# One program per engine for folding, convolutions and layers, and VectorE's comparison issued ahead of the next unit's maximum

## The edit

The three programs and the layers become one block with one stream for each engine. The barriers between them are gone; semaphores count on from image to image. The loads have three semaphores instead of one, and the first image's statistics wait for that image alone. Each image has its own normalised buffer (`yins`), and the second image's statistics and normalisation stand inside the first image's stream on VectorE. TensorE's layer stream waits for the first image's normalised rows only (`CONV_ROWS[0]`); VectorE makes those of the second image beside the first layer's work. The warm-up matmuls ahead of the layers are gone. In the unit loop the comparisons of unit s stand ahead of the maximum of unit s+1.

```diff
-        xin = kv_flat[:, 0:TOK]
-        yin = kv_flat[:, TOK:2 * TOK]
         xins = (xin, kv_flat[:, 2 * TOK:3 * TOK])
+        yins = (kv_flat[:, TOK:2 * TOK], kv_flat[:, 3 * TOK:4 * TOK])
...
+        def loads_and_spills(sp):
+            for dst, src in ((bn[:], conv_bn), (const[:], constants[:, 0:2 * P]), (cwq_in, ...), (cwp_in, conv_wp), (cwkv_in, conv_wkv)):
+                sp.dma_start(dst, src).then_inc(weights_in, 16)
+            sp.dma_start(xins[0], x[0]).then_inc(x_in[0], 16)
...
+        def convolutions_dve(dve):
+            fold_variance(dve)
+            group_statistics(dve, 0)
+            fold_dve(dve)
+            group_variance(dve, 0)
+            group_normalise(dve, 0)
+            group_statistics(dve, 1)
+            conv_softmax(dve, 0)
+            conv_diagonal(dve, 0)
+            group_normalise(dve, 1)
+            for g in range(G):
+                x1_moments(dve, 0, g)
+            for g in range(G):
+                x1_rows(dve, 0, g)
+            conv_softmax(dve, 1)
+            conv_diagonal(dve, 1)
...
-                    keep_warm(ps[:, XBANK + XBANKS - 1, :], WARM[0])
+                    convolutions_pe(pe)
+                    pe.wait_ge(const_ready, CONST_READY)
                     pe.wait_ge(layer_weights_in, 16 * LATE_LOADS)
+                    pe.wait_ge(conv_normed, CONV_ROWS[0])
...
+                    convolutions_dve(dve)
+                    dve.wait_ge(const_ready, CONST_READY)
+                    x1_moments(dve, IMAGES - 1, 0)
+                    x1_rows(dve, IMAGES - 1, 0)
+                    x1_moments(dve, IMAGES - 1, 1)
+                    block_mean(0)
+                    x1_rows(dve, IMAGES - 1, 1)
+                    dve.wait_ge(conv_normed, CONV_ROWS[1])
+                    largest(0)
                     for k in range(G, GROUPS):
                         moments(dve, xa, slots_of(k), slots_of(k), R * NORMS.index(("head", k)))
-                    block_mean(0)
-                    largest(0)
...
-                        largest(s + 1)
                         if now:
                             candidates(s, 0)
                             candidates(s, 1)
+                        largest(s + 1)
...
-        for b in range(IMAGES):
-            conv_stage(b)
         layers()
```

More of the change, by code:

```diff
@@ L195, in build @@
         conv_small = conv_flat[:, BANK * 2:BANK * 2 + 2 * T * H].rearrange("p (a t h) -> p a t h", a=2, t=T)
[L198 to L309, removed]
@@ L367, in build @@
         mw2 = own_flat[:, EXPERTS * C:2 * EXPERTS * C].rearrange("p (e c) -> p e c", e=EXPERTS)
-        x_in = sem("x_in")
+        x_in = [sem(f"x{b}_in") for b in range(IMAGES)]
         gstat_ready = sem("gstat_ready")
+        gmv_ready = sem("gmv_ready")
         gsum_ready = sem("gsum_ready")
+        gmom_ready = sem("gmom_ready")
+        gsquare_ready = sem("gsquare_ready")
         gpsum_ready = sem("gpsum_ready")
@@ L382, in build @@
         ctx_ps = sem("ctx_ps")
+        krec_ready = sem("krec_ready")
         ctx_ready = sem("ctx_ready")
         q_ps = sem("q_ps")
+        q_max = sem("q_max")
         q_less = sem("q_less")
+        q_total = sem("q_total")
         q_exp = sem("q_exp")
@@ new lines, in fold_pe @@
+        def fold_pe(pe):
+            pe.wait_ge(folded, 1)
+            nc.tensor.transpose(ps[:, 2, 0:2 * DH], cwkv_in, ident[0:2 * DH, 0:2 * DH])
+            for a in range(CH):
+                nc.tensor.transpose(ps[:, 0, a * P:(a + 1) * P], cwq_in[:, a, :], ident)
+            for a in range(CH):
+                nc.tensor.transpose(ps[:, 1, a * C:(a + 1) * C], cwp_in[:, a * P:(a + 1) * P], ident)
+            pe.wait_ge(bias_parts, 1)
+            pe.wait_ge(const_ready, 1)
+            for a in range(CH):
+                nc.tensor.matmul(ps[0:BIAS_PARTS, 3, a * P:(a + 1) * P], off_parts[:, :, a], identb[:], start=True, stop=True)
+            nc.tensor.matmul(ps[0:BIAS_PARTS, 4, 0:C], off_parts[:, :, 2], identb[:], start=True, stop=True).then_inc(folded_t, 1)
@@ new lines, in fold_variance, with fold_dve, link @@
+        def fold_variance(dve):
+            dve.wait_ge(weights_in, 16 * FOLD_LOADS)
+            for lo, n, v in ((0, 2, VQ), (2, 1, VP), (3, 1, VKV)):
+                ins = nc.vector.tensor_scalar(bn_var[:, lo:lo + n], bn[:, v:v + n], BN_EPS, None, ALU.add)
+            ins.then_inc(bn_ready, 1)
+        def fold_dve(dve):
+            steps = 0
+            def link(ins):
+                nonlocal steps
+                steps += 1
+                ins.then_inc(fold_chain, 1)
+                dve.wait_ge(fold_chain, steps)
+            dve.wait_ge(bn_veps, 1)
+            for lo, n, gamma in ((0, 2, GQ), (2, 1, GP), (3, 1, GKV)):
+                ins = nc.vector.tensor_tensor(bn_inv[:, lo:lo + n], bn_inv[:, lo:lo + n], bn[:, gamma:gamma + n], ALU.mult)
+            link(ins)
+            for a in range(CH):
+                nc.vector.tensor_scalar(cwq_in[:, a, :], cwq_in[:, a, :], bn_inv[:, a:a + 1], None, ALU.mult)
+            nc.vector.tensor_scalar(cwp_in, cwp_in, bn_inv[:, 2:3], None, ALU.mult).then_inc(folded, 1)
+            for lo, n, mean in ((0, 2, MQ), (2, 1, MP), (3, 1, MKV)):
+                ins = nc.vector.tensor_tensor(bn_off[:, lo:lo + n], bn_inv[:, lo:lo + n], bn[:, mean:mean + n], ALU.mult)
+            link(ins)
+            for lo, n, beta in ((0, 2, BQ), (2, 1, BP), (3, 1, BKV)):
+                ins = nc.vector.tensor_tensor(bn_off[:, lo:lo + n], bn[:, beta:beta + n], bn_off[:, lo:lo + n], ALU.subtract)
+            link(ins)
+            link(nc.vector.tensor_copy(off_rest[:], bn_off[:, 0:3]))
+            for part in range(BIAS_PARTS):
+                ins = nc.vector.tensor_copy(off_parts[:, part, :], off_rest[:])
+                if part == BIAS_PARTS - 1:
+                    break
+                link(ins)
+                link(nc.vector.tensor_tensor(off_rest[:], off_rest[:], off_parts[:, part, :], ALU.subtract))
+            ins.then_inc(bias_parts, 1)
@@ new lines, in group_statistics @@
+        def group_statistics(dve, b):
+            dve.wait_ge(x_in[b], 16)
+            for a in range(2):
+                nc.vector.bn_stats(gstats[:, a, :], xins[b][:, a * BANK:(a + 1) * BANK]).then_inc(gstat_ready, 1)
+            dve.wait_ge(gstat_ready, 2 * (b + 1))
+            nc.vector.bn_aggr(gmv[:], gstats[:]).then_inc(gmv_ready, 1)
+            dve.wait_ge(gmv_ready, b + 1)
+            nc.vector.tensor_copy(gsum[:, 0:1], gmv[:, 0:1])
+            nc.vector.scalar_tensor_tensor(gsum[:, 1:2], gmv[:, 0:1], gmv[:, 0:1], gmv[:, 1:2],
+                                           ALU.mult, ALU.add).then_inc(gsum_ready, 1)
@@ new lines, in group_normalise, with conv_softmax @@
+        def group_normalise(dve, b):
+            dve.wait_ge(grstd_ready, b + 1)
+            for g in range(G):
+                nc.vector.tensor_scalar(
+                    yins[b][:, g * BANK:(g + 1) * BANK].rearrange("c (r n) -> c r n", r=R),
+                    xins[b][:, g * BANK:(g + 1) * BANK].rearrange("c (n r) -> c r n", r=R),
+                    gmom[:, 0:1], grstd[:, 0:1], ALU.subtract, ALU.mult).then_inc(y_ready, 1)
+        def conv_softmax(dve, b):
+            pairs = T // 2
+            dve.wait_ge(kv_ready, 2 * (b + 1))
+            nc.vector.tensor_reduce(kmax[:], kv_c[0:DH, :], AX.X, ALU.max, negate=True).then_inc(kmax_ready, 1)
+            if b == 0:
+                group_variance(dve, 1)
+            for a in range(pairs):
+                dve.wait_ge(q_ps, pairs * b + a + 1)
+                two = slice(2 * a, 2 * a + 2)
+                nc.vector.tensor_reduce(qmax[:, two, :], ps[:, 2 + a, :].rearrange("p (t h d) -> p t h d", t=2, h=H),
+                                        AX.X, ALU.max).then_inc(q_max, 1)
+                dve.wait_ge(q_max, pairs * b + a + 1)
+                nc.vector.tensor_tensor(
+                    qs[:, two, :].rearrange("p t (h d) -> p (t h) d", h=H),
+                    ps[:, 2 + a, :].rearrange("p (h d) -> p h d", d=DH),
+                    qmax[:, two, :].rearrange("p t h -> p (t h)").unsqueeze(2).broadcast_to([P, 2 * H, DH]),
+                    ALU.subtract).then_inc(q_less, 1)
+            for a in range(pairs):
+                two = slice(2 * a, 2 * a + 2)
+                dve.wait_ge(q_exp, pairs * b + a + 1)
+                rows = qs[:, two, :].rearrange("p t (h d) -> p (t h) d", h=H)
+                totals = qsum[:, two, :].rearrange("p t h -> p (t h)")
+                nc.vector.tensor_reduce(totals, rows, AX.X, ALU.add).then_inc(q_total, 1)
+                dve.wait_ge(q_total, pairs * b + a + 1)
+                nc.vector.reciprocal(totals, totals).then_inc(q_inverse, 1)
+                if a == pairs - 1:
+                    dve.wait_ge(q_inverse, pairs * (b + 1))
+                    nc.vector.tensor_tensor(rows, rows, totals.unsqueeze(2).broadcast_to([P, 2 * H, DH]),
+                                            ALU.mult).then_inc(q_soft_last, 1)
```

(138 more changed lines are left out.)

270 lines of the change are left out of this document (78 added, 192 removed).

## The computation

```python
x = x + L0_conv(_gn(x), ...)          # group norm; 1x1 convolutions q, kv; softmaxes; context; 1x1 convolution
t = _to_tokens(x)                     # 1024 tokens of 128 channels for each image
t = t + L1_attn(_ln_t(t), ...)        # 4 attention layers (8 heads of 32), 2 feed-forward layers
t = t + L1_ffn(_ln_t(t), ...)         # mixture of 8 experts, top 2
x = _from_tokens(t, x)

# one attention layer: blocks of 4 tokens
sc = q @ mean_of_4(k) * scale                     # scores against 256 block means
pc = softmax(where(block ends before t, sc, -1e9))
oc = pc @ mean_of_4(v)
top = argmax(pc over blocks but its own)          # the block with the largest weight
of = attention over the own block and block `top` # the gathered block
ow = attention over the last 2 tokens
o = g0 * oc + g1 * of + g2 * ow
```

## Where the time went without the edit

| what | before |
|---|---|
| time, median of 3 | 1184.58 us |
| the profiled execution: its own time, span of its slowest core | 1180.86 us, 1179.0 us |
| granted TensorE clock, all cores | 0.964 to 0.971 |
| TensorE busy | 1059.1 us, 90% |
| VectorE busy | 921.7 us, 78% |
| ScalarE busy | 760.4 us, 65% |
| GpSimd busy | 685.2 us, 58% |
| TensorE busy from 200 to 600 us | 380.95 of 400 us, clock 1.00 |
| TensorE busy from 30 to 130 us | 72.6 of 100 us, clock 0.78 to 0.87 |
| comparison (L1747), 192 times | 144.4 us, mean 779 ns, 6% of the chain of waits |
| maximum (L1738, `neg_max`), 96 times | 90.4 us, mean 942 ns, 2% of the chain of waits |

### Profiler output for the unedited kernel

How to read it: one execution, slowest core, us unless ns; L and a number is a source line. 1 busy time by engine, 2 the same in 40 slices (tenths; PEclk the granted TensorE clock), 3 DMA queues, 4 the chain that set the end, 5 groups by cost and what they waited for, 6 DMA issues and landing times.

```text
span 1179.0 us, 22864 instructions; the slowest of 8 cores (1171.3 to 1179.0 us)
## 1 busy us (share of the span) xinstructions
PE 1059.1 (90%) x7530; PEld 732.7 (62%) x7530; DVE 921.7 (78%) x1801; ACT 760.4 (65%) x2365; POOL 685.2 (58%) x1072
## 2 busy tenths in 40 slices
PE   3866898999999999989999999999999998987898
PEld 1634565766676667656666666667666765654566
DVE  3462478979988898878887898889789877888686
ACT  2331767777777777768776777777777776763243
POOL 1211267576758676877677676675767676664310
PEclk9878889999999999999998999999999998998899
DMA  4000000000000000000000000000000000002000
GB/s 123 19 1 18 10 5 5 2 9 8 4 5 7 16 13 7 5 7 4 2 10 1 28 2 10 4 8 2 10 8 4 3 8 3 9 1 72 1 19 19
DMA packets 8035, 14.53 MB, mean 12 GB/s; under 512 B 1208, under 2 KB 3968, under 8 KB 7792
## 3 DMA queue, kind: packets, MB, share of 16 engines
q1 hardware_dynamic: 7920, 13.08, 3.5%
HBM read 6.80 MB, written 2.10 MB: 8 GB/s over the span
## 4 chain that ended last, share of the span: by engine, by line
PE 43%; DVE 31%; POOL 7%; issue 5%; ACT 4%; DVEq 0%; POOLq 0%; ACTq 0%
PE ps L1292 7%; DVE o_tok L1810 6%; PE ps L1331 6%; DVE hot L1747 6%; PE ps L1360 6%; DVE kv_part L996 3%; PE ps L1240 2%; POOL own_prod L1480 2%; DVE prod L1755 2%; ACT e_tok L1104 2%; DVE lg L1761 2%; PE ps L1299 2%; DVE neg_max L1738 2%; PE ps L1453 2%; DVE lg L1817 2%
## 5 line engine op out<-in xcount | busy, mean ns | idle before, releaser
L1104 ACT ACTIVATE e_tok<-ps,neg_max 128x128 f32<-128x128 f32 (+1 forms) x384 | 156.6, 423 | 90.6 <-DVE neg_max L1738 90.1
L1331 PE MATMUL ps<-kv_part,hot 128*128 128x256 f32 x1152 | 189.8, 308 | 4.2 <-DVE prod L1755 4.2
L1331 PEld LDWEIGHTS ps<-kv_part,hot 128*128 128x128 f32 x1152 | 156.6, 191 | 22.9 <-issue 15.1
L1292 PE MATMUL ps<-k_mean,big_a 32*128 32x256 f32 (+1 forms) x1024 | 154.8, 379 | 1.7 <-ACT e_tok L1104 1.1
L969 POOL TENSOR_TENSOR terms<-v_sel,pt 128x512 f32<-128x512 f32 x126 | 146.0, 1221 | 4.9
L1747 DVE TENSOR_SCALAR hot<-e_blk,e_top 128x512 bf16<-128x512 f32 x192 | 144.4, 779 | 0.9 <-PE ps L1360 0.7
L1810 DVE TENSOR_REDUCE o_tok<-terms 128x256 f32<-128x1792 f32 (+1 forms) x64 | 141.4, 2210 | 0.5 <-POOL terms L1516 0.4
L1041 ACT ACTIVATE e_blk<-ps 128x512 f32<-128x512 f32 x192 | 116.8, 618 | 28.5 <-PE ps L1360 27.1
L1738 DVE TENSOR_REDUCE neg_max<-ps 128x4 f32<-128x512 f32 (+1 forms) x96 | 90.4, 942 | 55.0 <-PE ps L1299 54.7
L1360 PE MATMUL ps<-const,e_tok 128*128 128x128 f32 x768 | 124.7, 286 | 0.7 <-DVE xa L1861 0.7
L1755 DVE TENSOR_TENSOR prod<-ps,qs 128x512 f32<-128x512 f32 x128 | 87.1, 680 | 42.3 <-ACT v_sel L1163 42.3
(11 more groups left out here) (241 smaller groups left out, 2290.9 us busy)
## 6 DMA issues: line engine op xcount, KB each, us to landing
kv_prev<-kv SPq DMA_DIRECT2D x16, 254.0 KB
w<-nsa_w SPq DMA_DIRECT2D x1, 1050.0 KB
w<-nsa_w SPq DMA_DIRECT2D x2, 525.0 KB, 3.5
kv<-x SPq DMA_DIRECT2D x2, 512.0 KB, 4.9
x_store<-v_sel SPq DMA_DIRECT2D x2, 512.0 KB, 2.6
own_prod<-moe_w SPq DMA_DIRECT2D x2, 512.0 KB, 4.8
qs<-x_store SPq DMA_DIRECT2D x2, 512.0 KB, 4.6
out<-kv SPq DMA_DIRECT2D x4, 256.0 KB, 2.2
```

Of the source, the lines that this page charges most:

```text
L1104: nc.scalar.activation(e_tok[:, s % 2, h, 0:n], score(s, h), ACT.Exp, bias=max_of(s)[:, h:h + 1], accum_out=sums[:, t, 0, a * HC + h:a * H ...
L1292: last = nc.tensor.matmul(score(u, h), qT[rows, a, t * P:(t + 1) * P], k_mean[rows, seg // G % 2, a, 0:n], start=pair == 0, stop=False)
L1331: last = nc.tensor.matmul(dst, one, kv_part[:, c, part, a * HC + h, :], start=(c == 0 and part == 0), stop=(c == g and part == PARTS - 1))
```

## A guess before measuring

Before the layers the prediction saw a chain with no engine full, in the units TensorE nearly full (380.95 of 400 us). Savings of 28 us ahead of the layers and 5 us from the swap gave 1151.5 us, range 1138 to 1164.

## Measured

The kernel now needs 3.5% less time.

| what | before | after |
|---|---|---|
| time, median | 1184.45 us (10 runs) | 1143.23 us (9 runs) |
| ratio of the times, 95% interval | 1 | 0.9649 [0.9634, 0.9664] |
| the profiled execution: its own time, span of its slowest core | 1180.86, 1179.0 us | 1142.65, 1140.9 us |
| spans of the eight cores | 1171.3 to 1179.0 us | 1133.5 to 1140.9 us |
| TensorE busy | 1059.1 us, 90% | 1056.0 us, 93% |

The kernel is 41.2 us faster. Some executions show a lower clock on one die and take some per cent longer; the ratios and their intervals leave these out. TensorE's busy time is almost the same: waiting went, and little work.

The account below looks back on a forecast made before the run.

Parts of the forecast that it names:

- About 28 us: Ahead of the layers: three gaps in TensorE's work go, 6 + 13 - 1 + 9.6 us saved.
- 6 us for the first kv matmul: Kernel start: with statistics beside the folding, the first kv matmul starts near 16 us, not 22.20: 6 us less.
- 13 us for the gap between the images: First image's last matmul to second image's first: all 13 us go, as the second image is normalised by then.
- 9.6 us ahead of the layers: From 101.06 us to the first layer transpose at 110.68: the gap goes, as that transpose needs only first-image rows.
- 1 us given back: Between the images: the second image's softmax waits for the first image's rows on VectorE, costing an estimated 1 us.
- 5 us gained: Units: TensorE regains most of 18.6 us waiting for the comparison, less later exponentials; 5 us gained net.
- the 18 us that the prediction allowed: Units: upper end of the swap's predicted effect, which lay between 10 us lost and 18 gained.
- The strongest way to a slower kernel: Units: exponentials bound all 128, each losing 0.5 us; 64 us added, about 1221 us; chance of slower 0.03.

## Afterwards

### Why the prediction was right in its sum and wrong in two of its terms

The forecast was 1151.5 us in a range of 1138 to 1164; measured are 1143.23 us, 41.2 us less than before. It put 28 us on the joined programs and 5 us on the swap of comparison and maximum. Measured one by one these are 22.9 and 18.7 us. One term was too high and the other too low, and that the time lies in the range is in part luck: the clock, which the prediction did not have in its sum, took about 6 us in one place and gave about 8 in another.

**The main cause is the joined programs, and the larger part of their gain is the time in which TensorE stood idle between the first matmuls and the layers.** From the slowest core before to the slowest core after, the span fell by 38.1 us: 20.7 ahead of the first layer's block mean, 13.5 in the body of the layers, 3.9 behind it. The joined programs alone, with the old order in the units, took 1161.91 us: 22.9 us less than the kernel before. With only the second image's normalisation put back to its old place, the changed kernel lost 16.0 us (1159.27 us): about 10 us of gap between the images, and the rest by a second image that three of eight cores then ran at half rate.

**"About 28 us" ahead of the layers: right for a core that runs at full rate, too high for the slowest.** Its parts were 6 us for the first kv matmul (measured 5.9), 13 us for the gap between the images, and 9.6 us ahead of the layers less 1 us given back (measured 8.3 together: second image's start to first layer transpose 42.1 us before, 33.8 after). Of these 19 us were to be saved when the second image begins, and 12.6 were. What failed is an assumption behind the sum, that the first image takes as long as before: on two cores of eight it took 39.7 us instead of 33.4, with q matmuls of 1.22 us for a pair instead of 0.70. With TensorE kept busy by 56 small matmuls while it waited for the loads and the folding, no core showed this and the kernel took 1139.45 us. On cores that were not slow, the first layer's block mean came at 84.3 us instead of 114.2 with the joined programs alone: 30 us. The metric is the slowest core, and that one pays for the clock.

**"5 us gained" by the swap: about right for the swap's own work, mis-sized for the kernel.** The direction and the trade were as argued. TensorE waited for the comparison at two lines, 18.6 and 7.1 us, of which the prediction read the first alone; after the change it waited 4.2 us. ScalarE's wait for the maximum rose from 86.4 to 96.9 us. Put on the kernel before, the swap measured 4.9 us. On top of the joined programs it measured 18.7 us, which by the intervals is anything from 12 to 25, so whether it lies beyond the 18 us that the prediction allowed is not settled. The term that was missing is the clock. With the joined programs and the old order the granted clock from 125 to 170 us was 0.89 on all eight cores; with the new order it was 1.00 on seven of eight, and the stretch between two block means there took 59.2 us instead of 67.0. The kernel before gives the price of this fall without any change of order: its cores with the fall took 868 us for the body of the layers, four of those without it 860, so 8 us. From there to the 855 us of the changed kernel are 5 us, which are the swap's own, and the part behind the body became about 2 us shorter.

That the swap keeps the clock up is not shown. In the kernel before, two cores had the same waits of 1.25 and 0.85 us one after the other, and the clock fell on one (0.74 from 164 to 180 us) and not on the other (1.00). With the swap put on that kernel, the clock fell there on all eight cores, where it had fallen on three. With the swap in the first 24 of 128 units only, the clock stayed at 1.00 from 125 to 170 us on six cores, and the body was 3.6 us shorter in the mean.

**The strongest way to a slower kernel** was that later exponentials bind every unit. They do not: ScalarE waited 10.5 us more in all, and the kernel became faster.

**A tempting reading that fell.** The comparisons' time fell from 144.4 to 101.0 us, as fewer of them were drawn out beside a GpSimd instruction, and one might put the gain down to that. In a form that was never drawn out (728 to 746 ns each, old order) the kernel took 1159.87 us against 1161.91 without it, with overlapping intervals, and TensorE still waited 27.7 us for the comparison, against 4.7 with the new order. So the long comparisons did not make TensorE wait; the place of the comparison in VectorE's stream did. That form takes as much VectorE time in all (137.8 us against 144.2), so what 43 us less of it are worth by themselves was not measured.

**Left open:** what decides whether the clock falls in the second stretch of the layers. It fell there on all eight cores with the joined programs alone, on three in the kernel before, on seven with the old order and the other form of comparison, on one in the changed kernel, and on all eight with the swap alone, whose waits were short (granted clock 0.83 to 0.91 from 130 to 180 us, bodies of 862 to 866 us). No run held the clock up in that place.

### What to carry to other kernels

Where one program ends and the next begins, list what each engine of the next one really needs. Here the second image needed none of the first image's last 13 us, and the layers needed one image's rows only. Price TensorE's idle time at its length, and look for changes of the clock on all cores, as the slowest one is the metric. When an order of instructions seems worth much, compare cores that had the same clock: the swap here looks like 18.7 us, and about 8 of them are a fall of the clock that came on some cores and not on others with the same waits. When an engine's busy time falls, ask whether a waiting engine got its input sooner: taking away every long comparison left TensorE's wait as it was.

### What the runs showed of the hardware

The same matmuls at the start ran at full or at half rate from core to core and from execution to execution: 0 to 4 cores of eight were slow in the seven profiles without warm-up matmuls, none in the one with them. The printed clock did not show it. From 16 to 26 us the profile gives 1.00 for the slowest core of the changed kernel, while its q pairs took 1.22 us (busy time and number of instructions of each engine, then the granted clock, DMA share, GB/s):

```profile
16.00:26.00 10.00, 9.72 (x18) 3.57 (x18) 4.79 (x12) 3.79 (x7) 0.55 (x1) 1.00 0.08 28
```

The trace's first clock record on that core is a rise to full speed at 42.7 us, on the six fast cores it is one at 19.4 to 21.3 us, and the column counts time without a record as 1.00. In later stretches the column did show it: 0.50 from 56 to 84 us beside pairs of the same 1.22 us, on a core of the kernel with the second image's normalisation put back. So at the start of a kernel the durations are to be read and not the clock: by them TensorE was at 1.2 of 2.4 GHz. The Trainium skill, "TensorE: Matmul & The Clock Gate", section "What's actually happening", says that the throttled state is the default and that activity releases it. The start agrees in part: the kv matmuls took 3.65 us cold and 1.90 behind the warm-up matmuls on five cores of eight, but 2.8 to 3.5 us on the three others. And on the slowest core of the changed kernel the release came late: TensorE was busy for 9.72 us of the ten in the row above, and its q pairs stayed at 1.22 us to their end at 32 us.

Later in the kernel the same waits went with a fall of the clock on one core and with none on another: 1.25 and 0.85 us one behind the other, then 0.74 or 1.00 from 164 to 180 us. Where the fall came, the layers took 8 us longer.
